# Graph network on one core: rounding in halves, a fourth unit selected ahead, twelve odd chunks with selected tiles

### What is the reference?

```python
# layer 0: h1..h4 = node projections, weights by node type; 3 edge types
w5e = einsum('mf,mfh->mh', edge_feat16, W5[edge_type]) + b5[edge_type]
num = sum(h3[dst] * (h4[src] + w5e), axis=-1)
score = softmax((num / 4.0)[:, None], axis=-1)[:, 0]
out0 = h1 + segment_sum(score[:, None] * (h2[src] + w5e), dst)
x = layernorm(x + out0)
# layer 1
m = relu(x[src] + (edge_feat32 @ We + be)) + 1e-7
ez = exp(m - segment_max(m, dst)[dst])
agg = segment_sum(m * ez / segment_sum(ez, dst)[dst], dst)
x = layernorm(x + (x + agg) @ Wm + bm)
```

### What was edited?

- The rounding of the table into three parts goes in two halves of the 25 tiles (13 and 12), so that ScalarE and VectorE take turns on them, and the one-hot of the first piece stands between.
- VectorE's fills and copies for later use move to an earlier place, its work on the last rows to a later one, behind the first two one-hots; TensorE's waits for the weights and for `s_mb_i` move behind the selection ahead.
- SyncE loads the indices of the first four units before the weights and the next zeroes, and those of the fifth before its wait for the zeroes.
- Four units are selected ahead, not three. Twelve odd chunks, not seven, are picked: 61 picked chunks, 31 units, the last with one chunk (256 columns). The pieces in the loop have about 7.2 tiles, not 6.9.

```diff
--- before.py
+++ after.py
@@ -66,15 +66,16 @@
 FEATS1 = 4
 ROUND = float(2 ** 23)
 MIDDLE = N_NODES // 2
-PICK_LEAD = 3
+KHALVES = (slice(0, KT), slice(KT, NT))
+PICK_LEAD = 4
 PICK_RING = 6
-PICKED = sorted([*range(0, CHUNKS, 2), 13, 25, 37, 49, 61, 73, 85])
+PICKED = sorted([*range(0, CHUNKS, 2), *range(5, CHUNKS, 8)])
 PICKS = len(PICKED)
 UNITS = -(-PICKS // 2)
 PIECES = [(u * NT + a, u * NT + b) for u in range(PICK_LEAD) for a, b in ((0, KT), (KT, NT))]
 AHEAD_PIECES = len(PIECES)
 while PIECES[-1][1] < UNITS * NT:
-    PIECES.append((PIECES[-1][1], min(UNITS * NT, PICK_LEAD * NT + round(6.9 * (len(PIECES) - AHEAD_PIECES + 1)))))
+    PIECES.append((PIECES[-1][1], min(UNITS * NT, PICK_LEAD * NT + round(7.2 * (len(PIECES) - AHEAD_PIECES + 1)))))
 
 
 def gnn_program(nc, t, out):
@@ -432,6 +433,9 @@
             sp.wait_ge(s_sel, NT)
             for a, b in ((0, WHOLE), (WHOLE, NP)):
                 sp.dma_start(of_node[a:b], H[a:b, :, C:3 * C]).then_inc(s_h24, 16)
+            sp.wait_ge(s_slots, 48)
+            for u in range(SLOTS):
+                sp.dma_start(slots_of_unit(u), rows_of_unit(u)).then_inc(slots_in[u], 16)
             sp.wait_ge(s_wzero, 2)
             for h in range(2):
                 b = h * C
@@ -443,9 +447,6 @@
             sp.dma_start(wm[C:C + 1, :], t["bm"]).then_inc(s_weights, 16)
             for z in range(ZEROS_EARLY, ZEROS_NEXT):
                 sp.dma_start(flat[z], zeros[:, :]).then_inc(s_injzero, 16)
-            sp.wait_ge(s_slots, 48)
-            for u in range(SLOTS):
-                sp.dma_start(slots_of_unit(u), rows_of_unit(u)).then_inc(slots_in[u], 16)
             for z in range(ZEROS_NEXT, ZEROS):
                 sp.dma_start(flat[z], zeros[:, :]).then_inc(s_injzero, 16)
 
@@ -477,12 +478,13 @@
                 load_features0(c, 0, halves(c))
                 load_keep(c, 0, halves(c))
 
-            sp.wait_ge(s_injzero, 16 * ZEROS)
-            sp.dma_start(idx[:, RING:CHUNKS, :], all_idx[:, RING:CHUNKS, :]).then_inc(s_idx[1], 16)
-
             def load_pick(u):
                 sp.wait_ge(hot_ready[0], last_piece(u - SLOTS) + 1)
                 sp.dma_start(slots_of_unit(u), rows_of_unit(u)).then_inc(slots_in[u % SLOTS], 16)
+
+            load_pick(SLOTS)
+            sp.wait_ge(s_injzero, 16 * ZEROS)
+            sp.dma_start(idx[:, RING:CHUNKS, :], all_idx[:, RING:CHUNKS, :]).then_inc(s_idx[1], 16)
 
             sp.wait_ge(s_fix_row, 1)
             sp.wait_ge(s_inj, 16 * NT)
@@ -494,7 +496,7 @@
 
             for c in range(2, CHUNKS):
                 s, r = c % 2, c // 2
-                for u in range(SLOTS, UNITS):
+                for u in range(SLOTS + 1, UNITS):
                     if c == max(2, first_piece(u) - AHEAD_PIECES - 3):
                         load_pick(u)
                 load_features0(s, r, halves(c))
@@ -667,10 +669,11 @@
                 act.activation(H[:, i, :].rearrange("p (q c) -> p q c", q=4)[:, 0::3, :],
                                bank[(NT + i) % 4][0:NP, 0:2 * C].rearrange("p (q c) -> p q c", q=2), ACT.Copy).then_inc(s_sel, 1)
             act.wait_ge(s_sel, 2 * NT)
-            act.activation(by_table(table0[0]), H_by_table, ACT.Copy).then_inc(s_rounded, 1)
-
-            act.wait_ge(s_left, 1)
-            act.activation(table0[1], left0, ACT.Copy).then_inc(s_rounded, 1)
+            for at in KHALVES:
+                act.activation(by_table(table0[0][:, at, :]), H_by_table[:, at, :, :], ACT.Copy).then_inc(s_rounded, 1)
+            for half, at in enumerate(KHALVES):
+                act.wait_ge(s_left, half + 1)
+                act.activation(table0[1][:, at, :], left0[:, at, :], ACT.Copy).then_inc(s_rounded, 1)
 
             def exponents(s, r, c):
                 act.wait_ge(diff_ready[s], r + 1)
@@ -748,7 +751,7 @@
 
             act.wait_ge(s_x1, GROUPS)
             act.activation(table[0][:, 0:NT, :], x1, ACT.Copy).then_inc(s_rounded, 1)
-            act.wait_ge(s_left, 3)
+            act.wait_ge(s_left, 5)
             act.activation(table[1][:, 0:NT, :], across, ACT.Copy).then_inc(s_rounded, 1)
 
             def messages(s, r, c):
@@ -844,8 +847,6 @@
             for i in range(NT):
                 ins = pe.matmul(bank[0][0:1, 0:C], mid_mask[:, i:i + 1], H[:, i, 3 * C:4 * C], start=(i == 0), stop=(i == NT - 1))
             ins.then_inc(s_h3, 1)
-            pe.wait_ge(s_weights, 16 * 10)
-            pe.wait_ge(s_mb_i, 1)
 
             def add_rows(s, c, which):
 
@@ -928,9 +929,12 @@
                                     start=True, stop=True)
                 ins.then_inc(runT[s], 1)
 
-            pe.wait_ge(s_left, 2)
             for p in range(AHEAD_PIECES):
+                if p < 2:
+                    pe.wait_ge(s_left, 3 + p)
                 pick0(p)
+            pe.wait_ge(s_weights, 16 * 10)
+            pe.wait_ge(s_mb_i, 1)
             for c in range(-1, CHUNKS - 2):
                 if AHEAD_PIECES + c + 1 < len(PIECES):
                     pick0(AHEAD_PIECES + c + 1)
@@ -982,7 +986,7 @@
                                         is_transpose=True, start=True, stop=True)
                     ins.then_inc(runT[s], 1)
 
-            pe.wait_ge(s_left, 4)
+            pe.wait_ge(s_left, 6)
             for half in range(2):
                 pick(0, half)
             for c in range(-2, CHUNKS + 1):
@@ -1115,6 +1119,15 @@
             then(dve.tensor_copy(shift[:, 1:NP], ident[0:NP, 0:NP - 1]))
             then(dve.tensor_copy(slot_of[:, :], slot_i[:, :]))
 
+            for s in range(2):
+                dve.memset(h3d[s][:, :], 0.0)
+                then(dve.memset(run[s][:, :], 0.0))
+            then(dve.memset(merge[:, :, :], 0.0))
+            for h in range(2):
+                for b in range(SPLIT):
+                    at = slice(b * C, (b + 1) * C)
+                    then(dve.tensor_copy(merge[at, h, h * C:(h + 1) * C], ident[at, at]))
+
             for i in range(NT):
                 dve.wait_ge(s_got[group_of(i)], 16 * size(group_of(i)))
                 ins = dve.tensor_scalar(le[i % 4][:, 0:ROW], found[:, i, :], node[:, i:i + 1], 0.0, ALU.is_le, ALU.add,
@@ -1141,30 +1154,25 @@
             then(dve.scalar_tensor_tensor(in_row[:, :], node[:, :], float(DUMP), in_row[:, :], ALU.add, ALU.mult))
             then(dve.tensor_tensor(tmp_n[:, :], tmp_n[:, :], in_row[:, :], ALU.add))
             dve.tensor_copy(first_i[0:NP, :], tmp_n[:, :]).then_inc(s_first_i, 1)
-            dve.wait_ge(s_h3, 1)
-            dve.tensor_copy(fix[0:1, :], bank[0][0:1, 0:C]).then_inc(s_fix_row, 1)
-            dve.wait_ge(s_mbps, 1)
-            dve.tensor_scalar(cross_i[:, :], bank[2][:, 0:1], 2.0, 1.0, ALU.mult, ALU.add)
-            dve.tensor_tensor(mb_i[:, :], bank[2][0:C, 0:1], lane[:, :], ALU.add).then_inc(s_mb_i, 1)
-            then(dve.tensor_tensor(last_row[:, :], last_row[:, :], has_edges[:, :], ALU.mult))
-            then(dve.tensor_scalar(last_i[0:NP, :], last_row[:, :], float(EP), None, ALU.add))
-            then(dve.tensor_tensor(last_row[:, :], last_row[:, :], not_cross[:, :], ALU.mult))
-            dve.tensor_scalar(last1_i[0:NP, :], last_row[:, :], float(EP), None, ALU.add).then_inc(s_last_i, 1)
-
-
-            for s in range(2):
-                dve.memset(h3d[s][:, :], 0.0)
-                then(dve.memset(run[s][:, :], 0.0))
-            then(dve.memset(merge[:, :, :], 0.0))
-            for h in range(2):
-                for b in range(SPLIT):
-                    at = slice(b * C, (b + 1) * C)
-                    then(dve.tensor_copy(merge[at, h, h * C:(h + 1) * C], ident[at, at]))
-
-            dve.wait_ge(s_rounded, 1)
-            dve.tensor_tensor(by_table(left0), H_by_table, by_table(table0[0]), ALU.subtract).then_inc(s_left, 1)
-            dve.wait_ge(s_rounded, 2)
-            dve.tensor_tensor(table0[2], left0, table0[1], ALU.subtract).then_inc(s_left, 1)
+
+
+
+            def left_over(half):
+
+                at = KHALVES[half]
+                dve.wait_ge(s_rounded, 1 + half)
+                dve.tensor_tensor(by_table(left0[:, at, :]), H_by_table[:, at, :, :], by_table(table0[0][:, at, :]),
+                                  ALU.subtract).then_inc(s_left, 1)
+
+            def lowest(half):
+
+                at = KHALVES[half]
+                dve.wait_ge(s_rounded, 3 + half)
+                dve.tensor_tensor(table0[2][:, at, :], left0[:, at, :], table0[1][:, at, :], ALU.subtract).then_inc(s_left, 1)
+
+            left_over(0)
+            left_over(1)
+            lowest(0)
 
             def one_hot0(p):
 
@@ -1235,7 +1243,19 @@
                 dve.tensor_tensor_scan(run[s][:, :], keep_late[s][:, :], p_prob[:, :], run[1 - s][:, CH - 1:CH],
                                        ALU.mult, ALU.add).then_inc(run_ready[s], 1)
 
-            for p in range(AHEAD_PIECES + 1):
+            one_hot0(0)
+            lowest(1)
+            one_hot0(1)
+            dve.wait_ge(s_h3, 1)
```

(13 more changed lines are left out.)

### What does the profiler show before the change?

The page is one execution under the profiler, slowest core; times in us unless marked ns, Lnnn a source line. Parts: engine busy times, 40 slices in busy tenths (PEclk is TensorE's granted clock), DMA queues, the critical chain, the costliest instruction groups (busy, mean ns, idle before and its releaser), DMA issues.

```text
span 1813.6 us, 28657 instructions
## 1 busy us (share of the span) xinstructions
PE 1624.9 (90%) x8720; PEld 1026.6 (57%) x8720; DVE 1629.0 (90%) x3313; ACT 784.6 (43%) x1508; POOL 1317.8 (73%) x1377
## 2 busy tenths in 40 slices
PE   6598999999999999999860799999999999999946
PEld 6544666666666666666550355555555555555535
DVE  6645999999999999999877599999999999999975
ACT  4201333333333333333331266666666666666651
POOL 5777777777777777777755677777777777777744
PEclk9799999999999999999985899999999999999975
DMA  9975565666666666666652266666666666666641
GB/s 303 372 215 144 173 185 168 185 169 184 171 184 169 185 172 182 173 181 170 180 155 67 64 186 187 186 186 184 184 184 187 185 184 186 185 182 186 178 138 49
DMA packets 216628, 322.18 MB, mean 178 GB/s; under 512 B 62017, under 2 KB 124026, under 8 KB 216347
## 3 DMA queue, kind: packets, MB, share of 16 engines
q1 hardware_dynamic: 128556, 147.55, 27.8%
q0 software_dynamic: 44016, 70.01, 19.0%
q10 hardware_dynamic: 43904, 102.79, 15.0%
HBM read 186.93 MB, written 133.22 MB: 177 GB/s over the span
## 4 chain that ended last, share of the span: by engine, by line
PE 41%; POOL 36%; issue 13%; DMA 4%; SPq 3%; DVE 2%; ACT 1%; ACTq 0%; DVEq 0%; POOLq 0%
POOL rows L609 31%; PE wide L872 20%; PE wide L881 4%; PE wide L854 4%; PE bank L927 2%; PE bank L909 2%; PE bank L918 2%; POOL block L599 2%; PE bank L894 2%; DMA d_inj<-zeros 1%; POOL d_inj L619 1%; POOL typed L629 1%; PE bank L826 1%; SPq L450 1%; PE wide L859 1%
## 5 line engine op out<-in xcount | busy, mean ns | idle before, releaser
L609 POOL DMA_INDIRECT rows<-d_x,idx x588 | 557.4, 948 | 186.6 <-issue 178.9
L599 POOL DMA_INDIRECT block<-d_h,idx x496 | 479.7, 967 | 151.2 <-issue 150.6
L970 PE MATMUL wide<-late,ntype_i 125*128 125x512 bf16 x975 | 220.5, 381 | 49.7 <-DVE ntype_i L1318 49.7
L872 PE MATMUL wide<-late,typed 125*128 125x512 bf16 x728 | 218.9, 382 | 19.3 <-DVE late L1178 19.3
L970 PE MATMUL wide<-edge_lists,ntype_i 125*128 125x512 bf16 x936 | 209.9, 379 | 0.0
L599 POOL DMA_INDIRECT rows<-d_h,idx x176 | 169.4, 962 | 53.7 <-issue 53.4
L690 ACT ACTIVATE keep_late<-keep 128x512 bf16<-128x512 bf16 x98 | 61.8, 630 | 332.3 <-DVE run L1235 332.3
L872 PE MATMUL wide<-edge_lists,typed 125*128 125x512 bf16 x672 | 199.9, 379 | 0.9 <-DVE late L1178 0.9
L970 PEld LDWEIGHTS wide<-late,ntype_i 125*128 125x128 bf16 x975 | 96.1, 99 | 156.0 <-DVE ntype_i L1318 50.1
L981 PE MATMUL wide<-ident,block 128*128 128x128 f32 x784 | 141.8, 306 | 36.5 <-DVE block L1358 28.0
L776 ACT ACTIVATE bank<-prob_wide 128x512 f32<-128x512 f32 x98 | 59.0, 602 | 210.3 <-DVE block L1358 207.5
(11 more groups left out here) (227 smaller groups left out, 3323.7 us busy)
## 6 DMA issues: line engine op xcount, KB each, us to landing
d_run<-block ACTq DMA_DIRECT2D x98, 512.0 KB
d_inj<-zeros SPq DMA_DIRECT2D x28, 896.0 KB, 15.0
inj<-d_inj SPq DMA_DIRECT2D x98, 256.0 KB
d_run<-stage ACTq DMA_DIRECT2D x98, 256.0 KB
feat<-in_ea16x3T SPq DMA_DIRECT2D x196, 96.0 KB
types<-d_type SPq DMA_DIRECT2D x196, 64.0 KB
keep<-d_keep SPq DMA_DIRECT2D x196, 64.0 KB
keep<-d_pen SPq DMA_DIRECT2D x196, 64.0 KB
```

The source lines that it names most:

```text
L599: pool.indirect_dma_start(out=ring[c % RING][:, j, h, :], out_offset=None, in_=d_h24, in_offset=bass.IndirectOffsetOnAxis(ap=idx[:, c, at: ...
L609: pool.indirect_dma_start(out=rows1[c % RING1][:, j, h, :], out_offset=None, in_=d_x1, in_offset=bass.IndirectOffsetOnAxis(ap=idx[:, c, at ...
L872: ins = pe.matmul(p_pick[s][:, 0:cols], table0[n][:, k, :], hot0[b][:, k - b * KT, 0:cols], start=(k == 0 and n == 0), stop=(k == NT - 1 a ...
L970: ins = pe.matmul(p_hot[s], table[q][:, SPLIT * k:SPLIT * (k + 1), :].rearrange("p b c -> p (b c)"), hot[s][:, k, :], start=(k == 0 and q ...
```

### What were the times without the change?

| what | value |
|---|---|
| time, median of 3 runs | 1814.39 us (1814.38 to 1814.49) |
| the profiled execution's own time | 1815.41 us |
| its span | 1813.6 us |
| TensorE matmuls busy | 1624.9 us (90%) |
| VectorE busy | 1629.0 us (90%) |
| ScalarE busy | 784.6 us (43%) |
| GpSimd busy | 1317.8 us (73%) |
| chain that ended last | PE 41%, POOL 36%, issue 13%, DMA 4% |

### What was predicted before the run?

The prediction took TensorE to bound the first layer's loop, GpSimd only its last seven or so steps. It summed 16.7 + 6 - 4 - 8 = +11 us on 1814.4 us, and forecast 1824 us, range 1806 to 1831.

### Did it help?

The edit cost 0.83% of the run time.

The kernel takes 1829.98 us (median of 8 runs, 1827.05 to 1833.10), the one before 1814.44 us beside it: ratio 1.0083, 95% interval 1.0072 to 1.0094, so 13 to 17 us slower. In a later session the same two kernels took 1829.76 and 1818.29 us, ratio 1.0071 (1.0054 to 1.0088): there the loss was 11.5 us and not 15.5, since the kernel before was slower; why isn't known.

What follows compares the result with a forecast made beforehand.

Steps and rivals of the forecast that it cites:

- TensorE bounds the loop, GpSimd only its last seven or so steps: First layer's edge loop: TensorE on the chain from 177.01 to 835.59 us, GpSimd's gathers only from 851.98.
- The larger pieces cost 0.19 us a step, 16.7 us in all: TensorE's selection in the loop: 7.2 tiles a chunk for 6.9, at 0.65 us a tile, for some 86 chunks.
- Three more steps with selection: Loop of the first layer: three more chunks carry selection, 8.4 instead of about 6.4 us each, 6 us.
- half-width last unit: Last unit selected in the loop: half the columns give back an estimated 4 us.
- The waits for gathers vanish: End of the first layer's loop: waits for GpSimd's gathers disappear, an estimated 8 us saved.
- The loop itself doesn't start earlier: Loop's third step hangs on the feature load ending at 163.04 us, though selection ahead begins about 12 us earlier.
- Ten gathers fewer: GpSimd in the first layer: five more selected chunks drop ten gathers, 12.7 us, but GpSimd is no longer last.
- the prediction's way to a faster time: Loop at GpSimd's pace, or starting that much earlier: ten gathers count fully, 1801.7 us; faster by over 0.2% given 0.2.

Runs made afterwards that it cites:

- the second profile: The changed kernel run once more, unaltered, for another profile: 1829.76 us, ratio 1.0071 to the kernel before; profiled execution 1829.48 us.

### Why was the prediction right, and what it sized wrongly?

Main cause: two streams of work run through the first layer's loop, and the later one sets its end. GpSimd gathers source rows, one transfer after another; TensorE selects the rows of the picked chunks with one-hot matmuls, in a piece for each step of the loop. Before, the two were nearly level, with GpSimd the later one. The change takes work from GpSimd and gives more to TensorE, so TensorE became the later one. From step 2 to step 88 of the loop's 98 TensorE is on the chain of waits without a gap, and this stretch grew from 706.86 to 724.16 us. With a third of the selection's matmuls left out the changed kernel fell from 1830.0 to 1811.8 us; the same edit in the kernel before gave nothing clear of noise (ratio 0.9991, 0.9982 to 1.0001).

- **TensorE bounds the loop, GpSimd only its last seven or so steps.** Right for the changed kernel, and wrong for the one before. There the chain of waits did lie on TensorE up to 850.7 us (13 steps ahead of the end, not seven), but GpSimd issued all its gathers of this layer without waiting longer than the usual 0.3 us for anything TensorE does, and TensorE with a third less selection changed nothing. So the gathers, all of them, set the end at 962 us. The forecast allowed for this with one term, the waits for gathers at the end, and so its sum held. In the changed kernel GpSimd issued its last gather 47.1 us before the first one behind the loop (23.5 us before): it no longer set the end.
- **The larger pieces cost 0.19 us a step, 16.7 us in all.** Right: measured 17.3 us, in both profiled executions. A tile is three matmuls, and a step with 21 matmuls takes 4.53 us for them, 215.7 ns each. The Trainium skill, TensorE: Matmul & The Clock Gate, section "Wait — 56ns, not 53.3ns?", gives 215.7 ns from start to start for 512 columns at full clock; the trace agrees, with a granted clock of 1.00 (2.4 GHz) from 200 to 800 us.
- **Three more steps with selection, +6 us, less 4 us for the half-width last unit: +2 us.** Measured +3.1 us together; the two terms don't show apart, and the 4 was an estimate without a row. The three steps take 7.0 to 7.6 us, not 8.4, against 6.2 to 6.5 before, and VectorE is on the chain there.
- **The waits for gathers vanish: -8 us.** Right in kind; the size was an estimate without a row, and that it came close is in part luck. Measured -6.7 us in one profile and -5.5 in the other. In the kernel before VectorE waited 4.53 us at step 95 alone, for TensorE that waited for rows; after, the steps from 92 to 95 take 6.3 us on average, 6.6 in the second profile.
- **The loop itself doesn't start earlier, as its third step hangs on a feature load.** Wrong by 3.3 us in the first profile and 1.3 in the second: that step (step 2) moved from 168.56 to 165.27 and 167.30 us. The selection ahead did begin about as forecast, at 74.14 us instead of 87.72 (13.6 earlier, 12 said), and the load of features did hold step 2 back as said; but that load itself landed at 159.87 and 162.07 us instead of 163.04. Part of this is that GpSimd's last write into the zeroed buffer, ahead of the load, came 1.4 and 0.7 us earlier; and the load took 12.58 and 13.16 us instead of 13.70.
- **Ten gathers fewer are worth 12.7 us if GpSimd sets the pace.** The count that matters was wrong. Chunk 5 is gathered before GpSimd scatters into the zeroed buffer (the injection), and there its two gathers only turn into waiting for the zeroes: GpSimd stood idle for 4.74 us, 0.41 before. Only eight gathers are dropped behind it, 8 x 1.25 = 10 us; the last gather came 13.1 us earlier in one profile and 9.6 in the other, with the 1.4 and 0.7 us of the injection in them. This cost the forecast nothing, as GpSimd no longer sets the end; in the prediction's way to a faster time (1801.7 us) it was a mistake. With nine odd chunks, two more than before but only one more behind the injection, the last gather was 1.7 us earlier and the kernel took 1811.9 us.
- **The sum.** The terms add up to +11 us, which gives 1825.4 us; the forecast says 1824, with no reason for the difference, and was 6 us too low. Measured was +15.5 us between the medians and +11.5 in a later session, while the spans of the two profiled executions grew by 9.4 and 13.9 us. One profile was 2.0 us under the kernel's fastest timed run; the other, near their median, is longer by 2.0 us in the start of the loop, by 0.6 us from there to its end, and by 1.9 us behind the loop. The last part, where nothing was changed, isn't explained.

How many chunks are picked, with four units ahead and the halves, shows the turn: seven odd ones 1816.6 us, nine 1811.9 us, twelve 1830.0 us. With seven and nine the gathers set the end (23.5 to 24.2 us from the last one to the first behind the loop); with twelve TensorE does. Where between nine and twelve it turns wasn't measured. Without the halves and the fourth unit ahead the twelve took 1842.4 us. So the preparation was worth 12 us, where TensorE was the limit; with seven odd chunks it was worth nothing, and cost 2 us (1816.6 against 1814.1 us, ratio 1.0009 to 1.0028).

The busy shares wouldn't have told. The windows view from 200 to 800 us (busy us of PE, PEld, DVE, ACT, POOL with counts, clock, DMA share, GB/s), before and after:

```profile
200.00:800.00 600.00, 600.00 (x3488) 392.59 (x3487) 579.39 (x1307) 214.13 (x445) 455.05 (x476) 1.00 0.63 177
200.00:800.00 600.00, 600.00 (x3475) 390.06 (x3474) 573.81 (x1294) 210.07 (x437) 455.18 (x476) 1.00 0.61 174
```

TensorE is busy for 600 of 600 us before and after, and VectorE for 579 and 574. The Trainium skill, Perfetto Trace Analysis, section "Identifying the Most-Contended Engine", says that the busy share of matmuls is no good measure of how close a kernel is to its roofline. This trace agrees as far as it goes: at the same 100% the end of one loop was set by GpSimd, which is busy for only 455 of the 600 us and yet never waits longer than its usual 0.3 us, and that of the other by TensorE.

### What carries over to other kernels?

Work that is moved from one engine to another pays only until the second one becomes the last to finish. So compare when the loop would end by each engine's work alone, not their busy shares: here the last gather plus 23.5 us against the end that TensorE's pieces alone would give. In the kernel before I estimate some 6 us between the two, from the 5.5 to 6.7 us of waiting that vanished, and the change put 17 us onto TensorE. A chain of waits over one engine doesn't show that relief there pays, where another engine runs beside it without a gap; only the run with a third of the matmuls left out did. Count the dropped work only where its engine doesn't wait anyway, and expect a third engine close behind (here VectorE, idle for 16 of 600 us once TensorE was relieved).

### What did the runs show that was not expected?

- GpSimd issues its gathers at nearly the same pace in all these kernels, mostly 0.94 + 0.30 us, with some longer ones 1.26 us on average: 474 to 476 of them from 200 to 800 us. Only with the twelve odd chunks and no preparation, where it waited for TensorE, were there 471.
- Where selection has ended, a step can also wait for its own loads. In the changed kernel the chain of waits goes there, at 922 us, from VectorE's scan over ScalarE's copy of `keep` and SyncE's queue to a feature load of 4.80 us, and VectorE waits 0.44 us for it; in the second profile that load took 5.99 us.
- The same kernel on the same inputs began its loop 2.0 us later in one profile than in the other, with the landing of one load, which took 12.6 us in one and 13.2 in the other. The loop, bounded by TensorE, passed the 2.0 us on to step 88 unchanged.
